# Running the sorted experts in two groups inside the MLP's block, and reordering attention's loads

## The diff under test

Three things change. The experts' region is split into two groups of two batches each, with 9 blocks in a group and 18 in all. Their program becomes a set of generators that run in the MLP's own block: from the turn after the last batch on, each of the remaining turns' steps first takes one step of the experts. Group 0 is ready to start once the second batch's slots are known. The tiles that the experts need are laid over tiles that the MLP no longer uses, and two of the PSUM buffers become fewer: the up results go from three banks to two and the transposes from two to one. Expert weights of the second matrix are loaded and split in the last MLP turns. The first group's results are read back and added to X while the second group is computed. In attention, the fourth tile's keys are loaded ahead of the last batch's stores, and the output projection's weights are loaded after all tiles.

```diff
-L1_BLOCKS = NT + L1_EXPERTS - 1
+L1_GROUPS = 2
+GROUP_BATCHES = B // L1_GROUPS
+GROUP_BLOCKS = NT // L1_GROUPS + L1_EXPERTS - 1
+L1_BLOCKS = L1_GROUPS * GROUP_BLOCKS
...
             heads.load_keys(sp, 0, 2, 0)
+            sp.wait_ge(heads.s_ready, 32)
+            heads.load_keys(sp, 0, 3, 1)
             store(3)
...
-            keys(1, 0, 1, 1)
             values(1, 0, 1)
             heads.wait_stored(sp, B - 1)
-            out_weights.load(sp, wo)
             with sp.Fori(1, B) as b:
                 pair(b * 2, b, 0)
                 pair(b * 2 + 1, b, 1)
+            out_weights.load(sp, wo)
...
-        def interleave(tile, *others):
+        def interleave(experts, tile, *others):
             for b in range(B + 2):
                 for i in range(MLP_T):
                     if b < B:
                         tile(b, i)
+                    else:
+                        next(experts)
                     for back, at, stage in others:
                         if at == i and 0 <= b - back < B:
                             stage(b - back)
                     yield
...
+            yield from interleave(experts, up, (2, 2, ranks), (1, 3, rows), (1, 6, columns), (2, 0, gate),
                                   *((0, i + 2, down(i)) for i in range(MLP_T - 2)), (0, 7, down(MLP_T - 2)), (0, 7, down(MLP_T - 1)))
+            yield from experts
...
-    UP, XT, HT, Y = (0, 1, 2), 3, (4, 5), (6, 7)
+    UP, XT, HT, Y = (2, 3), 4, 5, (6, 7)
...
+        def load_block(i):
+            if i % G == 0:
+                for b in range(i // G * GROUP_BATCHES, (i // G + 1) * GROUP_BATCHES):
+                    sp.wait_ge(d.scattered[b], 16 * TT)
...
+        load_down(0)
+        load_down(1)
+        yield
+        sp.wait_ge(own_h, 6)
+        for i in range(3):
+            load_block(i)
+        load_down(2)
+        load_down(3)
...
+        for i in range(3, N):
+            load_block(i)
+            if i == G + 3:
+                load_results(0)
+        store(0)
+        load_results(1)
+        store(1)
...
+        def first_group(s):
+            at = s - (G + 5) * C
+            if at == 0:
+                dve.wait_ge(gb_in, 16)
+            if 0 <= at < 4 * GROUP_BATCHES:
+                (added if at % 2 else scaled_rows)(at // 4, at // 2 % 2)
+        yield from steps((-2, block_lo), (-1, destination), (0, times), (1, split_h), (3, result), (0, first_group))
+        for b in range(GROUP_BATCHES, B):
+            for half in range(2):
+                scaled_rows(b, half)
+                added(b, half)
```

More of the change, by code:

```diff
@@ L1907, in __init__ @@
         self.slots_f, self.slots = sb("slots_f", [NT]), sb("slots", [NT], I32)
-        self.token, self.back, self.first = sb("token", [NT]), sb("back", [NT]), sb("first", [L1_BLOCKS])
+        self.token, self.back, self.first = sb("token", [NT]), sb("back", [NT]), sb("first", [GROUP_BLOCKS - 1])
+        self.slot0 = sb("slot0", [NT])
         self.second, self.count = sb("second", [NT], BF16), sb("count", [NT], BF16)
@@ L1953, in mlp_and_dispatch @@
         jump = k.sb(n("jump"), [P, TT], F32, c)
+        spare = k.sb("x_spare", [P, 2], F32, c)
+        share, to = k.sb("x_share", [P, 4], F32, c), k.sb("x_to", [P, 4], I32, c)
         S = lambda s: k.sem(n(s))
@@ L1990, in up_part, with down_part, turn @@
             return turn
+        def down_part(j, stage):
+            def turn(b):
+                if b == B - 1:
+                    stage(j)
+            return turn
+        x = sorted_experts(k, d, up_w, down_d, out, ExpertPlaces(
+            [hT[0][:, :, 0:2 * T], hT[1][:, :, 0:2 * T], *(w[:, 0:4, :].rearrange("p (e i) n -> p e (i n)", e=E) for w in (whi, wlo))],
+            [H[:, i * TT:(i + 1) * TT, :] for i in range(2)], H[:, 2 * TT:3 * TT, :], H[:, 3 * TT:4 * TT, :], hi, lo, whi[:, 4:6, :], wlo[:, 4:6, :],
+            ust[:, 1, :], [H[:, 0:TT, :], H[:, TT:2 * TT, :], yf.rearrange("p i n -> p (i n)").rearrange("p (t d) -> p t d", t=TT), H[:, 3 * TT:4 * TT, :]],
+            ust[:, 0, :], spare, share, to), own_h, l_ready, yf_done, filled)
         def up_tiles(j):
@@ L1996, in sync @@
         def sync(sp):
+            experts = x.sync(sp)
             def load_rows(b):
@@ L2017, in sync @@
                 sp.dma_start(ust[:, i % 2, :], up_d[i // L1_CHUNKS, :, (i % L1_CHUNKS) * W:(i % L1_CHUNKS + 1) * W]).then_inc(u_in[i % 2], 16)
+            next(experts)
             load_rows(3)
-            yield
+            yield from experts
         def gpsimd(pool):
+            experts = x.gpsimd(pool)
             pool.wait_ge(conv.z_ready, B * IT)
@@ L2027, in gpsimd @@
                       allow_small_or_imprecise_dtypes=True).then_inc(filled, 1)
-            pool.iota(d.back[:], pattern=[[-P, NT]], base=L1_BLOCKS * P - 1, channel_multiplier=-1,
+            for g in range(L1_GROUPS):
+                tiles = slice(g * NT // L1_GROUPS, (g + 1) * NT // L1_GROUPS)
+                pool.iota(d.slot0[:, tiles], pattern=[[P, NT // L1_GROUPS]], base=g * GROUP_BLOCKS * P, channel_multiplier=1,
+                          allow_small_or_imprecise_dtypes=True).then_inc(filled, 1)
+                pool.iota(d.back[:, tiles], pattern=[[-P, NT // L1_GROUPS]], base=GROUP_BLOCKS * P - 1, channel_multiplier=-1,
+                          allow_small_or_imprecise_dtypes=True).then_inc(filled, 1)
+            pool.iota(spare[:], pattern=[[P, 2]], base=B * T, channel_multiplier=1,
                       allow_small_or_imprecise_dtypes=True).then_inc(filled, 1)
-            pool.iota(d.first[:], pattern=[[P, L1_BLOCKS]], base=0, channel_multiplier=0,
+            pool.iota(d.first[:], pattern=[[P, GROUP_BLOCKS - 1]], base=0, channel_multiplier=0,
                       allow_small_or_imprecise_dtypes=True).then_inc(filled, 1)
@@ L2043, in scatter, with first_result @@
                                             in_=hrow[:, b % 2, t, :], in_offset=None).then_inc(d.scattered[b], 16)
-            wavefront((0, root), (0, scatter))
-            yield
+            def first_result(b):
+                if b == B - 1:
+                    next(experts)
+            wavefront((0, root), (0, first_result), (0, scatter))
+            yield from experts
         def scalar(act):
+            experts = x.scalar(act)
             def split(i):
@@ L2086, in scalar @@
                 yield
-            yield from interleave(tile, (0, 0, up_part(0, up_hi)), (0, 4, up_part(1, up_hi)), (0, 6, up_part(2, up_hi)), (0, 7, result),
-                       (1, 0, gate), (1, 6, columns), (2, 1, exponential))
+            yield from interleave(experts, tile, (0, 0, up_part(0, up_hi)), (0, 4, up_part(1, up_hi)), (0, 6, up_part(2, up_hi)), (0, 7, result),
+                       (1, 0, gate), (1, 6, columns), (2, 1, exponential), (0, 5, down_part(0, x.down_hi(act))), (0, 6, down_part(1, x.down_hi(act))),
+                       (1, 0, down_part(2, x.down_hi(act))), (1, 1, down_part(3, x.down_hi(act))))
+            yield from experts
         def vector(dve):
-            own = Chain(dve, own_dve)
+            own, experts = Chain(dve, own_dve), x.vector(dve)
             def split(i):
@@ L2172, in choose @@
                 dve.tensor_tensor_scan(out=d.count[:, cols], data0=d.zeros[:], data1=d.second[:, cols],
-                                       initial=d.count[:, b * TT - 1:b * TT] if b else 0.0, op0=ALU.add, op1=ALU.add).then_inc(n_ready, 1)
+                                       initial=d.count[:, b * TT - 1:b * TT] if b % GROUP_BATCHES else 0.0, op0=ALU.add, op1=ALU.add).then_inc(n_ready, 1)
                 own.link(dve.tensor_tensor(jump[:], d.second[:, cols], d.back[:, cols], ALU.mult))
@@ L2178, in choose @@
                 own.link(dve.tensor_copy(hrow[:, b % 2, :, D + 1], d.token[:, cols]))
-                own.link(dve.tensor_tensor(jump[:], jump[:], d.token[:, cols], ALU.add))
+                own.link(dve.tensor_tensor(jump[:], jump[:], d.slot0[:, cols], ALU.add))
                 own.wait()
@@ L2185, in place @@
                 dve.wait_ge(p_ready, b + 1)
+                g, last = b // GROUP_BATCHES, (b + 1) % GROUP_BATCHES == 0
+                if last:
+                    dve.wait_ge(t_ready, g + 1)
+                    own.link(dve.tensor_copy(d.n1[:], total))
                 dve.tensor_tensor(d.slots[:, cols], jump[:], before, ALU.subtract).then_inc(slots_done, 1)
-                if b == B - 1:
-                    dve.wait_ge(t_ready, 1)
-                    own.link(dve.tensor_copy(d.n1[:], total))
+                if last:
                     own.wait()
-                    own.link(dve.tensor_scalar(d.slots_f[:, 0:L1_BLOCKS - 1], d.first[:, 0:L1_BLOCKS - 1], d.n1[:, 0:1], None, ALU.add))
+                    own.link(dve.tensor_scalar(d.slots_f[:, 0:GROUP_BLOCKS - 1], d.first[:], d.n1[:, 0:1], None, ALU.add))
                     own.wait()
```

(288 more changed lines are left out.)

89 lines of the change are left out of this document (7 added, 82 removed).

## The program it belongs to

```python
# layer 0
scores = einsum('bhqd,bhkd->bhqk', Q, K) / sqrt(D_HEAD)          # causal mask, softmax, times V
# layer 1, end of the mixer
h = _rmsnorm(x)
m = relu(h @ W_mlp1.T) @ W_mlp2.T
x = x + ga * (x_mixer + m)                                       # per batch
# layer 1, experts (E = 2, FF = 1024)
h = _layernorm(x) * (1 + cb) + sb
probs = softmax(h @ gate_w.T); sel = argmax(probs); top_w = probs[sel]
y = (silu(h @ w_gate[sel].T) * (h @ w_up[sel].T)) @ w_down[sel].T
x = x + gb * (top_w * y)
```

## Where the time went without the edit

| what | value |
|---|---|
| time, median of 3 runs | 1180.3 us (1177.23 to 1182.08) |
| the profiled execution | 1183.18 us, span 1181.1 us |
| granted TensorE clock, mean over the span | 0.892 |
| TensorE matmul busy | 958.2 us (81%) |
| VectorE busy | 742.6 us (63%) |
| ScalarE busy | 650.9 us (55%) |
| GpSimd busy | 454.9 us (39%) |
| data moved | 123.13 MB, mean 104 GB/s |

### One profiled run, no edit

One profiled execution on the slowest core, in us unless ns is written; L12 is line 12 of the kernel. 1 busy time (PEld: TensorE's weight loads), 2 busy tenths in 40 slices (PEclk: granted clock), 3 DMA queues, 4 the chain that ended last, 5 costly groups with the idle time before them and its releaser, 6 DMA issues. The chain is left out here.

```text
span 1181.1 us, 21152 instructions
## 1 busy us (share of the span) xinstructions
PE 958.2 (81%) x5454; PEld 800.5 (68%) x5454; DVE 742.6 (63%) x1917; ACT 650.9 (55%) x1693; POOL 454.9 (39%) x637
## 2 busy tenths in 40 slices
PE   6678799999978743678999991479899974999993
PEld 2467688888866632557999990367687753888882
DVE  4875799999956653248655552898546773444444
ACT  3568889999952532248666662469744322333331
POOL 3477466666630665402444443475500221011000
PEclk9788999999988775789999996699899985999996
DMA  6067844444315222309444437410042203001104
GB/s 245 18 211 187 196 104 91 100 91 97 64 50 165 99 77 81 122 25 315 128 127 126 119 109 271 143 72 1 15 128 82 76 28 125 23 28 32 32 15 151
DMA packets 109546, 123.13 MB, mean 104 GB/s; under 512 B 44160, under 2 KB 82560, under 8 KB 109336
## 3 DMA queue, kind: packets, MB, share of 16 engines
q1 hardware_dynamic: 100856, 98.93, 29.4%
q0 software_dynamic: 8608, 23.20, 5.3%
HBM read 77.73 MB, written 44.35 MB: 103 GB/s over the span
## 5 line engine op out<-in xcount | busy, mean ns | idle before, releaser
L741 ACT ACTIVATE PR<-PS,nmax 128x128 f32<-128x128 f32 (+3 forms) x256 | 135.6, 552 | 12.8 <-DVE nmax L781 11.5
L658 POOL TENSOR_SCALAR PR<-PR,rinv 128x128 f32<-128x128 f32 (+3 forms) x256 | 131.9, 536 | 0.0
L781 DVE TENSOR_REDUCE nmax<-PS 128x1 f32<-128x128 f32 (+3 forms) x256 | 113.6, 481 | 19.9 <-PE PS L684 14.3
L1379 POOL DMA_INDIRECT r_results<-r_y,r_to x79 | 75.8, 960 | 113.5 <-DVE r_to L1434 77.3
L789 DVE TENSOR_TENSOR PTlo<-PS,PThi 128x512 fp32r<-128x512 f32 (+1 forms) x192 | 103.0, 590 | 2.9 <-ACT PThi L751 2.9
L751 ACT ACTIVATE PThi<-PS 128x512 fp32r<-128x512 f32 (+1 forms) x192 | 96.8, 545 | 5.7 <-PE PS L696 5.6
L683 PE MATMUL PS<-K,Q 128*128 128x128 f32 (+3 forms) x256 | 84.2, 388 | 10.9 <-DMA Q<-q_parts 6.7
L696 PE MATMUL PS<-ident,PR 128*128 128x128 f32 x640 | 85.8, 279 | 3.2 <-DVE PTlo L789 2.6
L712 PE MATMUL PS<-PThi,V 128*128 128x512 f32 (+3 forms) x256 | 85.3, 346 | 1.0 <-DVE PTlo L789 0.5
L2446 DVE TENSOR_TENSOR x_h<-PS,x_sg 128x256 f32<-128x256 f32 x68 | 28.9, 425 | 86.6 <-ACT x_sg L2400 86.6
L2400 ACT ACTIVATE x_sg<-PS 128x256 f32<-128x256 f32 x68 | 26.2, 385 | 96.0 <-PE PS L2540 96.0
(11 more groups left out here) (378 smaller groups left out, 3079.6 us busy)
## 6 DMA issues: line engine op xcount, KB each, us to landing
r_xg<-r_sorted SPq DMA_DIRECT2D x79, 129.0 KB
r_wst<-in_routed SPq DMA_DIRECT2D x16, 608.0 KB
K<-k_parts SPq DMA_DIRECT2D x64, 128.0 KB
Q<-q_parts SPq DMA_DIRECT2D x32, 128.0 KB
Q<-q_parts SPq DMA_DIRECT2D x64, 64.0 KB
V<-v_parts SPq DMA_DIRECT2D x64, 64.0 KB, 2.4
mlp_st<-r_results SPq DMA_DIRECT2D x8, 512.0 KB, 7.2
c_yg<-r_results SPq DMA_DIRECT2D x8, 512.0 KB, 8.2
```

What stands on the lines that cost most here:

```text
L658: pool.tensor_scalar(PR[:, e % 4, i, 0:w], PR[:, e % 4, i, 0:w], rinv[:, e % 4, i:i + 1], 1.0, ALU.mult, ALU.mult).then_inc(norm_done, 1)
L741: act.activation(PR[:, e % 4, i, 0:w], k.PS[:, i, 0:w], ACT.Exp, bias=nmax[:, e % 4, i:i + 1], accum_out=rsum[:, e % 4, i:i + 1]).then_inc ...
L781: dve.tensor_reduce(nmax[:, e % 4, i:i + 1], k.PS[:, i, 0:P * (i + 1)], AX_X, ALU.max, negate=True).then_inc(max_done, 1)
L1379: pool.indirect_dma_start(out=d.results, out_offset=bass.IndirectOffsetOnAxis(ap=to[:, i % TO_LANES:i % TO_LANES + 1], axis=0), in_=y[:, i ...
```

## Expected

Where the change acts, the prediction took waiting and then TensorE as the limit. About 15 us from the hole, 5 us at the end and 4 us in attention made about 24 us, so 1156 us, range 1146 to 1168.

## Measured

Run time went down by 1.7%.

The changed kernel takes 1159.2 us (median of 4 runs, 1156.81 to 1160.38) against 1180.3 us before: a ratio of 0.9833, 95% interval 0.9813 to 0.9852. That is 21.1 us less; 24 were forecast. The profiled execution took 1156.81 us with a span of 1155.1 us and a mean granted clock of 0.911.

What follows compares the result with a forecast made beforehand.

Steps and rivals of the forecast that it cites:

- The sum for the hole: After the last MLP matmuls: 33 - 7 - 9.5 - 8 + 6, about 15 us saved by filling TensorE's hole.
- The hole: From the last MLP matmuls near 961 us to the first expert matmul at 993.8 us, about 33 us, filled with first-group blocks.
- The tail's own TensorE work: In the hole after the last MLP matmuls: 11.4 us by the rows, about 7 us at full clock, stays.
- new stalls: On TensorE, as VectorE does 12 us of tail work in order beside the experts' operations: 6 us allowed.
- the first block's transposes and split: At the start of the experts' blocks in the tail: 2 us allowed as cost.
- The extra block: In the experts' region: one more block costs 9.5 us of TensorE time.
- a better start: At the experts' slow-clock and weight-splitting start: about 6 us recovered.
- its rival: VectorE's and ScalarE's in-order waits in mixed turns stop experts until the tail is done; about 1182 us, slower given 0.02.
- The fewer PSUM banks: In the experts: should not bind, as the chain from up result to split is shorter than a 2.3 us step.
- The end: Final scaling and adding on VectorE: two of four batches move beside the second group's matmuls, about 5 us less.
- the attention term: In attention: the earlier load removes a 6.1 us wait for the fourth tile's Q, V is pushed back; 4 us saved.
- the two other terms: The filled hole before the experts, about 15 us saved, and the final scaling and adding, about 5 us saved.

## Review

### Why the prediction was right in its direction and main term, and where it was wrong

**The main cause.** The kernel got faster because TensorE, which had little to do while the last MLP batch was normalized, gated, ranked and scattered, now runs the first group's expert blocks in that time. With those turns left unfilled and everything else of the change kept, the kernel took 1173.0 us instead of 1159.2: 13.8 of the 21.1 us. The attention part of the change brought nothing, so the rest comes from the other changes to the experts: two groups, and the second matrix loaded and split early. From the third batch's gate logits to the end of the span, the kernel before needed 220.0 us (1181.1 - 961.15), the changed one 200.2 (1155.1 - 954.94) and the one with the tail unfilled 213.7 (1169.6 - 955.94). This stretch alone has 19.8 us of the gain: 13.5 from filling the turns and 6.3 from these other changes. Those 6.3 are 8.5 us of earlier start, as the experts no longer wait for the last batch's scatter and reload, and 4.5 us less work at the end, against 6.7 us more for 18 blocks instead of 17.

**The sum for the hole came out as a whole: 15 us forecast, 15.3 measured** (199.5 us from the third batch's gate logits to the end of the last matmul before, 184.2 after). Its terms were off by 3 to 4 us in both directions, so part of the agreement is luck.

- The hole was forecast at 33 us and was 32.7: before, the first expert matmul came that long after the third batch's gate logits began.
- The tail's own TensorE work (7 us), new stalls (6 us) and the first block's transposes and split (2 us) were forecast at 15 us together and cost 10.7: 2.2 us of gate logits stay ahead of the first expert matmul, and the 18 blocks take 182.0 us from first to last matmul when mixed with the tail, against 173.5 us when not. The 11.4 busy us from which the 7 were estimated held 1.2 us (960.00 to 961.15) of the MLP's last matmuls.
- The extra block less a better start was forecast at 9.5 - 6, or 3.5 us, and cost 6.7: 173.5 us for 18 blocks without a tail in between, 166.8 for 17 before. With the block at 9.5 us the better start gave 2.8 us, half of what was allowed.

**The stall was not where it was forecast.** The prediction laid 6 us of stalls on VectorE's 12 us of tail work. VectorE was busy 9.7 of the 10 us from 965 to 975 us, and TensorE was busy for all of them. The window of the changed kernel (busy us of TensorE, its weight load, VectorE, ScalarE and GpSimd, then granted clock and DMA share):

```profile
965.00:975.00 10.00, 10.00 (x48) 8.53 (x47) 9.70 (x31) 2.69 (x8) 5.21 (x5) 0.79 0.20 68
```

The one long stall, 3.9 us at 960 us, began with ScalarE, which takes its work in order: it waited 3.2 us for the load of the last quarter of the second expert matrix, split it and loaded an activation table, all ahead of the first SiLU that TensorE's transposes needed. The prediction had such in-order waits of ScalarE only in its rival, where they would have kept the whole hole; here they kept 3.9 us. The timeline of ScalarE in the changed kernel:

```profile
957.51 0.21 ACT L2124 ACTIVATE m_ex<-m_lg 128x8 f32<-128x8 f32 x1
960.96 1.06 ACT L2612 ACTIVATE m_wlo<-H 128x1024 fp32r<-128x1024 f32 x1 [3.23 <-DMA H<-in_down]
962.03 1.28 ACT L2473 ACT_TABLE_LOAD   x1
963.33 0.66 ACT L2473 ACTIVATE H<-PS 128x256 f32<-128x256 f32 x2
```

The granted clock then stood at 0.51 from 964.2 to 969.2 us. With that split moved two steps back, the stall and the lower clock were gone from the trace, and from the third batch's gate logits to the end of the span it took 3.5 us less; the median, 1158.3 us, does not show it.

**The fewer PSUM banks did not bind, as forecast.** From 989 us to the last matmul at 1139 us TensorE's waits sum to 0.7 us.

**The end was right: 5 us forecast, 4.5 measured.** From the last matmul's end to the end of the span it took 20.5 us before and 16.0 after, as VectorE has two batches left to scale and add instead of four.

**The step that failed is attention: 4 us forecast, none measured.** The prediction counted the 6.1 us wait for the fourth tile's Q as removed and took 2 us off for V behind the delayed stores. But the queue of SyncE issues in order, and the nine stores that had stood ahead of Q now stood ahead of V. TensorE waited 2.3 us for Q and 4.3 us for V, 6.5 us in all, where it had waited 6.7 us for Q. The output projection began at 347.56 us, before at 347.52. With attention's loads put back and the experts kept as changed, the kernel took 1158.1 us, so the reordering is worth nothing that the times show. With V of the third tile also ahead of the stores it took 1151.9 us, and attention ended 7.3 us sooner: the wait had been on the path all along, and only half of the loads had been moved out of its way. The Trainium skill says in DMA: Bandwidth & Descriptors, section "Issuing engines are not separate DMA queues", that issuing from several engines saves only the sequencer's time to start a transfer, which is usually small beside the transfer. The last of the nine stores, of 1 MB, agrees: it took 1.2 us to issue and landed 8.1 us after its issue. But in one queue the issues add up: the nine stores hold it for 10.8 us (126.05 to 136.81 us). No run here issued these loads from a second engine.

The forecast of 1156 us is thus 3 us under the measured 1159.2: the attention term was 4 us too high, and the two other terms together are right within about 1 us.

### What to carry to other kernels

When one batch's serial tail leaves TensorE empty, look for work that does not depend on that tail and give it steps in the same turns; price it by the hole less the work that the split adds, here one more padded block and 8.5 us of mixed-in work. When a load is moved ahead in an in-order queue, list what its consumer needs next and what the move pushes back: removing the first wait pays only if the next load in line is moved too. An in-order engine that both prepares weights and feeds the pipeline should take the preparation only when its load has surely landed.

### What the runs showed of the hardware beyond what was expected

The lower clock outlasts the wait. After 3.9 us without a matmul, the same up matmuls were spaced 0.43 us for more than 2 us and then 0.23 us. The rows are of the chain that ended last in the changed kernel, in that stretch (start, us, what):

```profile
967.05 0.43 PE PS L2630
967.47 0.43 PE PS L2631
...
972.68 0.24 PE PS L2630
972.92 0.23 PE PS L2631
```

The granted clock was 0.51 from 964.2 to 969.2 us and 1.00 from there on. These are the two levels, 1.2 and 2.4 GHz.

Mixing the gate's exponential into the experts' SiLU makes ScalarE switch its tables twice. Its timeline in the changed kernel:

```profile
984.18 0.38 ACT L2478 ACTIVATE m_whi<-PS 128x256 fp32r<-128x256 f32 x1
984.58 1.28 ACT L2124 ACT_TABLE_LOAD   x1
985.87 0.21 ACT L2124 ACTIVATE m_ex<-m_lg 128x8 f32<-128x8 f32 x1
986.10 1.28 ACT L2473 ACT_TABLE_LOAD   x1
```

The two loads take 2.6 us, and TensorE waits for neither. The Trainium skill, in ScalarE: Activation LUTs, section "What ACT_TABLE_LOAD costs", puts a load at about 1283 ns with about 1380 ns of drain on top. The 1.28 us agrees; of the drain nothing shows in these rows, where each load starts within 0.02 us of the end of the instruction ahead of it, so here a switch costs 1.3 us.
